# Attention on one core: near and far probabilities in one place per key block, weighted sums in eight pieces of 512 columns, second half's rows in descending order

### What is the reference?

```python
B, N, E = 8, 1024, 256; H, D = 16, 16
q, k, v = (split_heads(x @ W.T + b) for W, b in ...)      # B, H, N, D
gates = sigmoid(...)                                      # from x, per head and query
gated_bias = (gate_a * (gate_b * gru_const - 1.0) + 2.0) * pos_bias
scores = einsum('bhid,bhjd->bhij', q, k) / sqrt(D) + gated_bias
attn = softmax(scores, axis=-1)
out = einsum('bhij,bhjd->bhid', attn, v)
# pos_bias is constant for keys that lie further than MAX_DISTANCE = 200 from the query
```

### Which lines change?

The transposed probabilities of a half, near and far, go into one tile `wt` with 24 block places per head (6 key blocks with 4 query blocks each); the two key blocks that are far for every query of the half stay in `far_t`, of which there are two and not three. `weigh` runs over the eight key blocks, each with all 512 queries. The rows of a unit's second half are taken in descending order (query blocks 7, 6, 5, 4). The far product of the first group is now three matmuls of 128 columns and that of the second two of 256, and `exp_far` writes them with a stride. The waits that free the tiles, and the wait ahead of the next stage's first loads, are set anew.

```diff
 NR = 16
 NH = 2 * NU
 NX = NH * NR
-NEAR_A = (((0, 1), (0, 1), (0, 1, 2), (1, 2, 3)), ((4, 5, 6), (4, 5, 6), (4, 5), (5, 6)))
-NEAR_B = (((2,), (2, 3), (3, 4), (5, 4)), ((2, 3), (7, 3), (6, 7), (7,)))
-NEAR_AV = (((1, 0, 4), (2, 0, 4), (0, 0, 3), (3, 1, 3), (4, 2, 2), (5, 3, 1)),
-           ((6, 0, 4), (5, 0, 4), (7, 1, 3), (4, 0, 3), (3, 0, 2), (2, 0, 1)))
-FAR = ((((6, 0, 4),), ((7, 0, 4),), ((5, 0, 3), (3, 0, 1)), ((4, 0, 2), (0, 3, 1))),
-       (((1, 0, 4),), ((0, 0, 4),), ((2, 1, 3), (4, 3, 1)), ((3, 2, 2), (7, 0, 1))))
+NEAR_A = (((0, 1), (0, 1), (3, 0, 1), (1, 5, 2)), ((5, 2, 6), (6, 7, 4), (6, 7), (6, 7)))
+NEAR_B = (((2,), (3, 2), (2, 4), (3, 4)), ((3, 4), (3, 5), (5, 4), (5,)))
+FAR = ((((3, 0, 1), (0, 3, 1), (5, 2, 1)), ((5, 0, 2), (4, 0, 2)), ((6, 0, 4),), ((7, 0, 4),)),
+       (((2, 1, 1), (7, 0, 1), (4, 3, 1)), ((3, 2, 2), (2, 2, 2)), ((1, 0, 4),), ((0, 0, 4),)))
 NF = 4 * len(FAR[0])
-FAR_AV = (((0, 6, 0, 4, 0), (1, 7, 0, 4, 0), (2, 5, 0, 3, 0), (2, 3, 0, 1, 3), (3, 4, 0, 2, 0), (3, 0, 3, 1, 2)),
-          ((0, 1, 0, 4, 0), (1, 0, 0, 4, 0), (2, 2, 1, 3, 0), (2, 4, 3, 1, 3), (3, 3, 2, 2, 0), (3, 7, 0, 1, 2)))
-FAR_READ = (1, 2, 4, 6)
-AV_STEP = (0, 2, 3, 5, 6, 6, 7, 9, 11, 12, 13, 14)
-NEAR_N = len(NEAR_AV[0])
-AV_N = NEAR_N + len(FAR_AV[0])
+SPOT = (1, 2, 4, 0, 5, 3)
+AV_KEYS = ((1, 2, 0, 3, 5, 4, 6, 7), (6, 5, 7, 4, 2, 3, 1, 0))
+AV_FAR = (None, None, 0, 0, 1, 1, 2, 3)
+AV_STEP = (0, 2, 4, 6, 8, 10, 12, 14)
+AV_N = len(AV_STEP)
+FREE_AT = {0: 3, 4: 4, 8: 6}
 FAR_AT, AV_AT, RAW_AT, INV_AT, END_AT = 6, 10, 25, 33, 40
 assert REACH <= 2 * P and NF == NR and AV_N == len(AV_STEP) and AV_STEP[-1] < NR
 
...
     return SIDE - (i * P - LO)
 
 
-def place(s, j, c):
-
-    if s == 0:
-        return 4 * j + c if j < 4 else 14 + c if j == 4 else 3
-    return 4 * (j - 4) + c if j >= 4 else 16 + c if j == 3 else 3
+def spot(s, j):
+
+    return SPOT[j] if s == 0 else 5 - SPOT[7 - j]
+
+
+def far_place(half, s, f):
+
+    pieces = FAR[s][f]
+    j, q, n = pieces[0]
+    b = 4 * spot(s, j) + q
+    step = 4 * spot(s, pieces[1][0]) + pieces[1][1] - b
+    if n == 1:
+        return half[:, b:b + step * (len(pieces) - 1) + 1:step, :]
+    return half.rearrange("p (g b) n -> p g (b n)", b=step)[:, b // step:b // step + 2, b % step * P:(b % step + n) * P]
 
 
 def attend(nc, a, batch, q_d, k_d, far_d, v_d, gate_d, slab_d, neg_d, rc_d, ot_d, ident, xg_d, acc_d, fill, filled, near_0, first_loads):
 
 
-    NG, NFB = 3, 3
+    NG, NFB = 3, 2
     with ExitStack() as es:
         def sb(name, shape, dt=F32):
             return es.enter_context(nc.sbuf_tensor(name, shape, dt))
...
         gbias = [sb(f"gbias{k}", [P, WIDE]) for k in range(NG)]
         tot = [sb(f"tot{k}", [P, N]) for k in range(2)]
         probs = [sb(f"probs{k}", [P, 5 * P]) for k in range(2)]
-        near_t = [near_0, sb("near_t1", [P, 4, 18, P])]
+        wt = [near_0, sb("wt1", [P, 4, 24, P])]
         load_chunk, w_o, b_o, merge_w, bias_zero = first_loads
         far_t = [sb(f"far_t{k}", [P, 4, 512]) for k in range(NFB)]
         negm = [sb(f"negm{k}", [P, NR]) for k in range(2)]
...
         block = es.enter_context(nc.Block())
         assert SPARE // RT // FILL * 9 <= NX
 
-        FIRST_LOADS = NX - 2 * NR + END_AT - 3
+        FIRST_LOADS = NX - NR + AV_AT + AV_STEP[-1] + 1
         MORE_LOADS = NX - NR + END_AT - 3
 
         def where(x):
...
 
         def block_of(x):
 
-            return x // 4 % NI, x % 4
+            q = x // 4 % 4
+            return q if x // NR % 2 == 0 else 7 - q, x % 4
 
         @block.sync
         def _(sp):
...
                     row = (g % 2 * 4 + hh) * D
                     sp.dma_start(ot_d[g // 2, b, row:row + D, s * 512:(s + 1) * 512], rcb[32 * hh:32 * hh + D, :]).then_inc(ot_stored, 16)
 
-            sp.dma_start(near_t[1][96:128, 0, 0:NI, :].rearrange("p c n -> p (c n)"), a["c_ind"]).then_inc(ind_in, 16)
+            sp.dma_start(wt[1][96:128, 0, 0:NI, :].rearrange("p c n -> p (c n)"), a["c_ind"]).then_inc(ind_in, 16)
             load_gates(1)
             load_q(1, 0)
             load_k(1)
...
                     sp.dma_start(xg_d[row:row + FILL * RT, :].rearrange("(n p k) e -> p n (k e)", p=P, k=2),
                                  fill[:].rearrange("p (o e) -> p o e", o=1).to_broadcast([P, FILL, 2 * XW])).then_inc(filled, 16)
                 if x == FIRST_LOADS:
-                    sp.wait_ge(weighed, (NH - 2) * AV_N + NEAR_N)
+                    sp.wait_ge(weighed, (NH - 1) * AV_N)
                     load_chunk(sp, 0)
                     sp.dma_start(w_o, a["wo"].rearrange("(c p) n -> p c n", p=P)).then_inc(merge_w, 16)
                     sp.wait_ge(bias_zero, 1)
...
                     gated(x)
                 if x >= NR and x % NR == NG:
                     split_neg(x // NR - 1)
-            pool.wait_ge(weighed, (NH - 2) * AV_N + NEAR_N)
+            pool.wait_ge(weighed, (NH - 1) * AV_N)
             pool.memset(b_o, 0.0).then_inc(bias_zero, 1)
 
         @block.tensor
...
                     pe.wait_ge(v_in[k], (h // 4 + 1) * 16)
                     if h >= 1:
                         pe.wait_ge(raw_done, h)
-                if m < NEAR_N:
-                    j, q, n = NEAR_AV[s][m]
-                    c = place(s, j, q)
-                else:
-                    f, j, q, n, c = FAR_AV[s][m - NEAR_N]
-                    pe.wait_ge(far_exp, h * NF + 4 * f + 4)
+                j = AV_KEYS[s][m]
+                if AV_FAR[m] is not None:
+                    pe.wait_ge(far_exp, h * NF + 4 * AV_FAR[m] + 4)
                 for hh in range(4):
-                    if m < NEAR_N:
-                        of = near_t[h % 2][:, hh, c:c + n, :].rearrange("p c n -> p (c n)")
+                    if m < AV_N - 2:
+                        of = wt[h % 2][:, hh, 4 * spot(s, j):4 * spot(s, j) + 4, :].rearrange("p c n -> p (c n)")
                     else:
-                        of = far_t[(4 * h + f) % NFB][:, hh, c * P:(c + n) * P]
-                    mm = pe.matmul(po[32 * hh:32 * hh + 32, q * P:(q + n) * P], vs[k][:, j, 32 * hh:32 * hh + 32], of,
+                        of = far_t[m - AV_N + 2][:, hh, :]
+                    mm = pe.matmul(po[32 * hh:32 * hh + 32, :], vs[k][:, j, 32 * hh:32 * hh + 32], of,
                                    start=m == 0, stop=m == AV_N - 1, skip_group_check=True)
                 mm.then_inc(weighed, 1)
 
...
         def _(dve):
             def indicate(hh):
                 dve.wait_ge(ind_in, 16)
-                dve.tensor_copy(ks[1][96:128, hh, :], near_t[1][96:128, 0, 0:NI, :].rearrange("p c n -> p (c n)")).then_inc(consts_set, 1)
+                dve.tensor_copy(ks[1][96:128, hh, :], wt[1][96:128, 0, 0:NI, :].rearrange("p c n -> p (c n)")).then_inc(consts_set, 1)
 
             def bias_and_max(x):
                 u, h, r = where(x)
...
                 i, hh = block_of(x)
                 s, q = h % 2, i % 4
                 dve.wait_ge(turned_b, x + 1)
-                if r == 0 and h >= 2:
-                    dve.wait_ge(weighed, (h - 2) * AV_N + NEAR_N)
-                at = [place(s, j, q) for j in NEAR_B[s][q]]
+                if r in FREE_AT and h >= 2:
+                    dve.wait_ge(weighed, (h - 2) * AV_N + FREE_AT[r])
+                at = [4 * spot(s, j) + q for j in NEAR_B[s][q]]
                 step = at[1] - at[0] if len(at) > 1 else 1
-                dve.tensor_copy(near_t[h % 2][:, hh, at[0]:at[-1] + 1:step, :], pb[:, 0:len(at), :]).then_inc(copied_b, 1)
+                dve.tensor_copy(wt[h % 2][:, hh, at[0]:at[-1] + 1:step, :], pb[:, 0:len(at), :]).then_inc(copied_b, 1)
 
             def read_neg(h):
                 dve.wait_ge(neg_turned, h + 1)
...
 
             def exp_far(h, t):
                 s, f, hh = h % 2, t // 4, t % 4
-                g = 4 * h + f - NFB
                 w = sum(n for _, _, n in FAR[s][f]) * P
-                if hh == 0 and g >= 0:
-                    act.wait_ge(weighed, g // 4 * AV_N + NEAR_N + FAR_READ[g % 4])
+                if t == 0 and h >= 2:
+                    act.wait_ge(weighed, (h - 1) * AV_N)
+                if hh == 0 and f >= 2 and h >= 1:
+                    act.wait_ge(weighed, (h - 1) * AV_N + AV_N - 3 + f)
                 act.wait_ge(far_done, h * NF + t + 1)
-                act.activation(far_t[(4 * h + f) % NFB][:, hh, 0:w], bank(h * NF + t)[:, 0:w], ACT.Exp).then_inc(far_exp, 1)
+                of = bank(h * NF + t)[:, 0:w]
+                if f >= 2:
+                    act.activation(far_t[f - 2][:, hh, :], of, ACT.Exp).then_inc(far_exp, 1)
+                else:
+                    of = of.rearrange("p (c n) -> p c n", c=len(FAR[s][f]))
+                    act.activation(far_place(wt[h % 2][:, hh], s, f), of, ACT.Exp).then_inc(far_exp, 1)
 
             def copy_a(x):
                 u, h, r = where(x)
                 i, hh = block_of(x)
                 s, q = h % 2, i % 4
                 act.wait_ge(turned_a, x + 1)
```

(10 more changed lines are left out.)

### What does the profiler show before the change?

How to read it: one execution, slowest core, us unless ns; L and a number is a source line. 1 busy time by engine, 2 the same in 40 slices (tenths; PEclk the granted TensorE clock), 3 DMA queues, 4 the chain that set the end, 5 groups by cost and what they waited for, 6 DMA issues and landing times. The chain is left out here.

```text
span 3600.0 us, 61906 instructions
## 1 busy us (share of the span) xinstructions
PE 3243.8 (90%) x20776; PEld 2097.0 (58%) x20776; DVE 2155.9 (60%) x5248; ACT 2125.3 (59%) x4147; POOL 1290.7 (36%) x1772
## 2 busy tenths in 40 slices
PE   7996999999999999999999997663699999999992
PEld 4553554545544454544545454552588888888882
DVE  5676888888888888888888883664011111111115
ACT  3555998988988898888989882110222332232231
POOL 3334444444444444444444430345222222222221
PEclk9998999999999999999999998775899999999996
DMA  6667232323232332323233214432466666666666
GB/s 202 214 212 195 57 74 70 77 73 80 65 84 64 91 73 70 78 62 91 65 86 71 71 48 144 135 115 77 172 199 211 213 199 200 210 212 198 199 205 209
DMA packets 287199, 465.22 MB, mean 129 GB/s; under 512 B 58642, under 2 KB 195732, under 8 KB 268210
## 3 DMA queue, kind: packets, MB, share of 16 engines
q1 hardware_dynamic: 250418, 409.82, 38.2%
q0 software_dynamic: 25728, 34.82, 4.6%
q10 hardware_dynamic: 10752, 16.78, 1.2%
HBM read 316.38 MB, written 144.45 MB: 128 GB/s over the span
## 5 line engine op out<-in xcount | busy, mean ns | idle before, releaser
L833 DVE CUSTOM_DVE_ANT_0 tot<-sc,gbias 128x1024 f32<-128x1024 f32 x1024 | 1239.3, 1210 | 28.4 <-POOL gbias L691 27.7
L691 POOL TENSOR_SCALAR gbias<-slab_a,gs 128x484 f32<-128x484 f32 x1024 | 683.3, 669 | 949.8 <-DVE negm L833 925.8
L887 ACT ACTIVATE probs<-tot,negm 128x640 f32<-128x640 f32 (+2 forms) x1024 | 766.3, 748 | 65.2 <-DVE negm L833 63.4
L1437 ACT ACTIVATE f_hid<-f_ph,f_w_up 128x256 f32<-128x256 f32 (+1 forms) x584 | 268.1, 459 | 679.5 <-PE f_ph L1396 674.5
L733 PE MATMUL sc<-ks,qs 120*128 120x512 bf16 x2048 | 618.4, 383 | 53.6 <-DVE negm L833 35.8
L896 ACT ACTIVATE far_t<-fb 128x512 f32<-128x512 f32 x1013 | 574.4, 567 | 92.1 <-PE fb L773 82.1
L845 DVE COPY near_t<-pb 128x256 f32<-128x256 f32 (+1 forms) x1024 | 397.6, 388 | 210.4 <-PE pb L754 203.3
L1396 PE MATMUL f_ph<-f_xt,f_w_up 128*128 128x256 f32 (+1 forms) x2336 | 485.8, 366 | 12.0 <-DMA f_w_up<-in_w_up 11.2
L906 ACT ACTIVATE near_t<-pa 128x256 f32<-128x256 f32 (+1 forms) x1024 | 448.1, 438 | 71.2 <-PE pa L745 56.7
L1408 PE MATMUL f_py<-f_w_down,f_hid 128*128 128x256 f32 x2176 | 481.6, 379 | 0.0
L745 PEld LDWEIGHTS pa<-ident,probs 128*128 128x128 f32 x2560 | 328.7, 141 | 240.4 <-issue 94.7
(11 more groups left out here) (188 smaller groups left out, 2985.8 us busy)
## 6 DMA issues: line engine op xcount, KB each, us to landing
f_w_down<-in_w_down SPq DMA_DIRECT2D x73, 1152.0 KB, 5.3
f_w_up<-in_w_up SPq DMA_DIRECT2D x73, 1028.0 KB, 7.8
xg_d<-fill SPq DMA_DIRECT2D x113, 260.0 KB, 2.8
ks<-k_d SPq DMA_DIRECT2D x192, 128.0 KB, 4.2
qs<-q_d SPq DMA_DIRECT2D x384, 64.0 KB
v_d<-vt SPq DMA_DIRECT2D x16, 1024.0 KB, 6.1
vs<-v_d SPq DMA_DIRECT2D x32, 512.0 KB, 4.3
rcb<-rc_d SPq DMA_DIRECT2D x64, 256.0 KB
```

The source lines that it names most:

```text
L691: pool.tensor_scalar(gbias[x % NG][:, SIDE:SIDE + BAND], slab[:, hh, :], gs[u % 2][:, i, hh:hh + 1], 1.0, ALU.mult, ALU.mult).then_inc(gbi ...
L833: dve.tensor_tensor_reduce(tot[x % 2][:], sc[:, x % 2, :], gbias[x % NG][:, w:w + N], -1.0, 3.0e38, ALU.add, ALU.min, negm[h % 2][:, c:c + ...
L887: act.activation(probs[x % 2][:, 0:hi - lo], tot[x % 2][:, lo:hi], ACT.Exp, bias=negm[h % 2][:, c:c + 1], scale=-1.0).then_inc(near_done, 1)
```

### What were the times without the change?

| | |
|---|---|
| median of 3 runs (lowest to highest) | 3610.06 us (3607.52 to 3610.82) |
| profiled execution | 3601.82 us, span 3600.0 us |
| TensorE matmuls busy | 3243.8 us, 90% |
| VectorE busy | 2155.9 us, 60% |
| ScalarE busy | 2125.3 us, 59% |
| GpSimd busy | 1290.7 us, 36% |
| TensorE's idle time from 1000 to 1500 us with a releaser | 8.4 us for VectorE's maxima, 3.1 us for ScalarE's far exponentials |

### Did it help?

The edit cost 0.73% of the run time.

The changed kernel takes 3632.51 us (median of 10 runs), the kernel before 3608.79 us in the same series. The ratio is 1.0073, with a 95% interval from 1.0056 to 1.0089: slower by 24 us where 30 us less were forecast.

The account below looks back on a forecast made before the run. The prediction took TensorE to set the attention stage's pace: 46 us saved by fewer places, less 10 us for more far products and 6 us for ScalarE waits, gives 30 us less, 3580 us, range 3560 to 3603.

Parts of the forecast that it names:

- TensorE sets the pace: Attention stage: TensorE is the limit, busy 486.96 of 500 us, against 432.82 for VectorE and 441.62 for ScalarE.
- The saving on TensorE: Weighted sums in 8 places per half, not 11: 0.72 us per half, 46 us over 64 halves, less 10 us.
- the far products: Attention stage: four more far products per half, estimated at 0.05 us each, cost up to 13 us.
- the fixed cost of a place: Each place where TensorE issues a piece of the weighted sums costs about 0.24 us besides its blocks.
- ScalarE's new waits: With pieces on every second row, a pair takes TensorE 3.50 us and ScalarE 3.18 us; new waits 6 us.
- the list of waits: Waits expected: ScalarE 6 us; buffers nothing, pieces being read rows ahead; next stage's load has some forty rows of slack.
- The strongest case against: Strict alternation: ScalarE and single buffers set a row pair to 3.64 us or more, about 3628 us; slower given 0.09.

### Why was the prediction wrong?

**Main cause.** Beside regrouping the weighted sums, the change takes the rows of a unit's second half in descending order. VectorE's final multiply of a half needs reciprocals that VectorE computes seven rows earlier and that travel by DMA in between: stored to memory, then loaded spread over the partitions. The new order put the cheap rows (three or four near key blocks and not five) under that trip. For the halves whose reciprocals travel there, a unit's first ones, the time from the reciprocals to the multiply fell from 12.53 to 11.53 us. Where these halves waited, the trip took 13.05 us (median from reciprocal to data). 29 of 30 such halves then held up VectorE, where none had before, and TensorE ran dry behind it: 105.5 us of idle time in the attention's stream of rows and not 53.3 us. The row order alone, put into the kernel before, cost 30 us (3640.12 against 3609.89 us). The whole change with the multiply four rows later took 3535.67 us, 74 us below the kernel before.

**"TensorE sets the pace" was half right.** It was busy 487 of 500 us, and less work for it is worth time. But its remaining idle time was not spread: from 600 to 1900 us it waited 21.0 us for VectorE, and VectorE 13.7 us for the reciprocals. Moving the multiply of the kernel before by four rows gave 47 us. That is more than its 17.5 us of waits for the reciprocals explain; the multiply's own 0.7 to 0.9 us on VectorE also delayed TensorE where it stood, and how the 47 us divide between the two was not measured. Nothing in the busy shares shows such an edge.

**The saving on TensorE: right in net, partly by luck.** The prediction took 46 us for three fewer places per half at which TensorE issues a piece of the weighted sums, less 10 us, with 13 us as the most, for more far products. With the multiply four rows later in both kernels and the same row order, the regrouping took TensorE's busy time from 1767.1 to 1734.1 us, 33 us, close to the 36 us. But the far products cost nothing: 384 columns hold TensorE for 0.17 to 0.18 us whether in two matmuls or in three. And the fixed cost of a place was a little too high: a piece of 512 columns adds 1.08 us, as taken, in rows with two transposes for VectorE's copy (2.13 us against 1.05), but 1.00 us in rows with one (2.08 against 1.08). The two errors go opposite ways. They do not add up to all of the 13 us between 46 and 33; the rest was not traced.

**ScalarE's new waits: put at 6 us, in fact about 1 us.** By the same pair of kernels TensorE's waits for ScalarE's far exponentials rose from 0.5 to 1.5 us. Its idle time rose by 10 us (26.9 to 37.2 us), but for other things: 6.5 us more behind VectorE's maxima, where VectorE waited 6.4 us more for GpSimd's biases, and 2.7 us for the load of the keys. End to end the regrouping is worth 21.6 us there and not 30 us, of the right sign.

**The step that failed** is the list of waits. It counted the waits for tile buffers and the next stage's loads at nothing. That held as far as the traces show: from 600 to 1900 us no engine is listed as waiting for such a buffer, and with the multiply four rows later what lies behind the stream takes 1443.8 us, against 1443.2 us in the kernel before. But it gave the new row order no price, because the order adds no work. It left out the one wait that is placed by rows and not by its data: the load of the reciprocals, seven rows ahead of its use. VectorE's waits for it came to 51.2 us in the first halves, from 0, and to 24.4 us in the second, from 17.5 us. The order alone accounts for 25.4 and 24.4 us of them; the other 26 us came with the regrouping.

**The strongest case against, with its time of 3628 us, came near the measured 3632.51 us for a wrong reason.** It let ScalarE and the single buffers hold up the pairs of rows. (Its 1.82 us a row against 1.80, over 1024 rows, would give 3630 us.) TensorE's waits for ScalarE's far exponentials in fact fell from 8.3 to 0.8 us between 600 and 1900 us.

**Why it cost more than the waits.** With the store of the reciprocals issued earlier and VectorE's program untouched, the stream became 73.8 us shorter for 63.4 us of VectorE's waits: 59.7 us of TensorE's idle time and 14.1 us in which it had been busy longer with the same instructions. One such moment in the changed kernel: after 2.94 us without work the granted clock was 0.52 and two score matmuls took 1.04 us instead of 0.59 us. The lower level held for 72.8 us of the changed kernel's stream and for 31.1 us of this one's. The later multiply gave 97.7 us of stream for 75.4 us of waits, but there the place of the multiply has a share, as the row behind it shows: 1.61 us with the multiply ahead of it, without any wait for data, and 1.16 us with the multiply four rows later. In the changed kernel the regrouping's saving was used up: against the kernel before with the descending order alone, TensorE was busy 24.1 us less and idle 25.0 us more.

**What made the trip long.** The store of the reciprocals was issued 4.0 us after they were there, behind a store, a wait and a load for another half in the same in-order queue, and the load had to wait 1.7 us or more for that store to land. Issued first, with VectorE's rows unchanged, the store brought the kernel to 3554.83 us. The Trainium skill, page "DMA: Bandwidth & Descriptors", section "Anatomy of one DMA — SWDGE (gpsimd) path", puts the fixed cost of a DMA issued by GpSimd at about 2.0 us, apart from the bytes it moves. The 8 KB store here is issued by SyncE, so it takes another path; it landed 1.7 us (median) after its issue, a little less. What stays open is why the load itself lands later in the changed kernel, and with it the 26 us of waits that came with the regrouping: 7.23 us after its issue in the first halves that waited, where in the kernel before about 6.8 us at most can have passed (12.53 less 5.7 us), and 7.00 us with the descending order alone. The next unit's keys are issued 2.42 us behind it, and not 3.88 us or, with the order alone, 2.93 us; that they delay it was not tried by itself.

### What carries over to other kernels?

In a software pipeline a transfer that is placed "n rows ahead" has a deadline in rows, and rows have no fixed length. Before rows are reordered or made cheaper, list every such trip, subtract its length from the time of the rows under it, and look for those with less than a microsecond to spare; a wait total that is small but spread over many periods is their mark. Put the trip's first DMA ahead of other round trips in an in-order queue, or take its result later, before judging the change on top. Where an instruction is moved for such a test, its own time moves with it; a second test that shortens the trip and leaves the instruction in place tells the two apart.

### What did the runs show that was not expected?

- A wait of VectorE can cost TensorE more than its length: with the store issued earlier, 63.4 us of waits less gave 73.8 us of stream, 14.1 us of it as busy time, while the time at the lower clock level fell from 72.8 to 31.1 us.
- The place of a short instruction can count as much as its wait. In the kernel before, the multiply four rows later removed 17.5 us of waits and gave 42.3 us of stream: 26.1 us of idle time and 16.2 us of busy time, of which the clock can explain little, as the time at the lower level fell by 3.4 us only.
- A gap need not lower the clock: in the changed kernel, after 1.52 us of idle time at 1211.17 us and after 2.10 us at 1122.05 us, the two score matmuls took 0.60 us, the full speed.
- Three bf16 matmuls of 128 columns with three weight loads take 0.17 to 0.18 us, as long as two that share the same 384 columns.
